# Seven graph layers by half groups, with the node's own term added inside the dense sum

### What does this kernel compute?

```python
# GCN, three times
h2 = h * deg_inv_sqrt[:, None]
agg = segment_sum(h2[src], dst)
agg = (agg + h) * deg_inv_sqrt[:, None]      # h is the node's own term
h = relu(agg @ W.T)
# LightGCN, three times
x = segment_sum(norm[:, None] * x[src], dst); out = out + x
# GIN, once
agg = segment_sum(x[src], dst)
h = relu(((1.0 + eps) * x + agg) @ W1.T + b1)
h = h @ W2.T + b2
```

### What does the change do?

All seven layers are unrolled in ticks of half a chunk. Outputs are made by half groups (7 tiles, 14 halves per layer); `rT`, `xc`, `sq`, `tmp`, `hb` have half their width. The own term is split into fp16 high and low halves on VectorE (`own`); for dense targets it is added in the PSUM bank of the dense sum by matmuls against a scaled unit matrix, for the gathered targets it starts `tail`. `hT`, `hst`, `WT`, `G1T` and the transposes are gone. Tail sums stand at fixed ticks over the whole layer and reach into the next one by 16, 12, 8, 6, 5, 4 and 3 ticks. The result is stored by halves. The placement matrix is still one operation of 128x1024 for a batch.

```diff
+LATE = [16, 12, 8, 6, 5, 4, 3]
+def tail_tick(n, e):
+    return TICKS * n + LATE[n] + -(-(270 + 101 * (e + 1)) // 36)
+def output_tick(n, h):
+    if h < DENSE_HALVES:
+        return TICKS * n + (2 * LAYER_CHUNKS if h == DENSE_HALVES - 1 else 24 * (h // 2) + (20 if h % 2 == 0 else 24))
+    return tail_tick(n, HALF_NEEDS[h] - 1) + 1
...
 # SyncE
+                for c in range(SLOTS):
+                    load(0, c)
+                for h in range(H_OUT):
+                    store(0, h)
+                for tick in range(LAST_TICK):
+                    for n, h in OUTPUTS_AT.get(tick - 3, ()):
+                        store(n + 1, h)
+                    n, c = divmod(tick // 2 + SLOTS, LAYER_CHUNKS)
+                    if tick % 2 and n < LAYERS:
+                        load(n, c)
...
 # VectorE, ahead of the first layer
-                with dve.Fori(0, GROUPS) as g:
-                    norm(ch, at, h[:, at, :], g + 1)
-                    split(nc, ch, scaled(ch, h[:, at, :], inv1, g), table[0][:, at, :], sq[:, :, :]).then_inc(S["input"], 1)
+                for h in range(H_OUT):
+                    norm(h, hb[:, :, :], h + 1)
+                    give_table(0, h, scaled(hb[:, :, :], inv1, h))
+                    give_own(0, h, hb[:, :, :])
...
 # TensorE, end of a dense sum
+                    if second and own_too:
+                        pe.wait_ge(S["own"], own_index(n, h) + 1)
+                        for k in range(first // P, (first + BC - 1) // P + 1):
+                            lo, hi = max(first, k * P), min(first + BC, k * P + P)
+                            last = mm(ps_a[:, b, lo - first:hi - first], own[:, k, :], unit16[:, 1, lo - k * P:hi - k * P], start=False, stop=(hi == first + BC))
...
+                def turn_own(n, h):
+                    pe.wait_ge(S["own"], own_index(n, h) + 1)
+                    for i, part in enumerate(own_pieces):
+                        pe.wait_ge(S["begun"], owns_before(n, h) + i)
+                        for j, t in enumerate(range(part.start, part.stop)):
+                            last = mm(ps_t[:, 2, j * P:(j + 1) * P], own[:, HN * h + t, :], unit16[:, 0, :], start=True, stop=True)
+                        last.then_inc(S["own_up"], 1)
...
 # TensorE, output of a GCN tile
-                            mm(o, sums_of(g, t * P, P), WHL[n][:, :], start=True, stop=False)
-                            last = mm(o, hT[:, at], WT[n][:, :], start=False, stop=True)
+                            last = mm(o, sums_of(h, t * P, P), WHL[n][:, :], start=True, stop=True)
```

More of the change, by code:

```diff
@@ L1225, with own_tick, outputs_in_order @@
 NORMS = [2, 5]
+H_OUT = 2 * GROUPS
+HN = GT // 2
+HC = HN * P
+DENSE_HALVES = DENSE_UNITS * UC // HC
+LAYER_CHUNKS = len(PARTS) * (BANKS * FULL + MIXED_BANKS)
+LAYER_BANKS = BANKS * FULL + MIXED_BANKS
+TICKS = 2 * LAYER_CHUNKS
+OWN = [n for n, k in enumerate(KINDS) if k != LIGHT]
+LATE = [16, 12, 8, 6, 5, 4, 3]
[5 more added lines that the diff above has]
+    return tail_tick(n, HALF_NEEDS[h] - 1) + 1
+def own_tick(n, h):
+    if n == 0:
+        return 17 + h - DENSE_HALVES
+    return output_tick(n - 1, h) + 5
+def outputs_in_order(n):
+    return sorted(range(H_OUT), key=lambda h: (output_tick(n, h), h))
+OUTPUT_RANK = [{h: r for r, h in enumerate(outputs_in_order(n))} for n in range(LAYERS)]
+TAILS_AT, OUTPUTS_AT, ENDS_AT, OWNS_AT = ({} for _ in range(4))
+for _n in range(LAYERS):
+    for _e in range(TAIL_GROUPS):
+        TAILS_AT.setdefault(tail_tick(_n, _e), []).append((_n, _e))
+    for _h in outputs_in_order(_n):
+        OUTPUTS_AT.setdefault(output_tick(_n, _h), []).append((_n, _h))
+    if _n in OWN:
+        for _h in range(DENSE_HALVES, H_OUT):
+            OWNS_AT.setdefault(own_tick(_n, _h), []).append((_n, _h))
+LAST_TICK = max(max(TAILS_AT), max(OUTPUTS_AT)) + 1
 def dense(nc, T, A_units, w, out, G):
@@ L1259, in dense @@
         ps_a = c.enter_context(nc.psum_tensor("ps_a", [P, BANKS, 512], F32))
-        ps_t = c.enter_context(nc.psum_tensor("ps_t", [P, 4, 512], F32))
-        ps_w = ps_t[:, 3, 256:256 + W]
-        S = G["signals"]
+        ps_t = c.enter_context(nc.psum_tensor("ps_t", [P, 3, 512], F32))
+        ps_w = c.enter_context(nc.psum_tensor("ps_w", [P, 512], F32))[:, 0:W]
+        S = dict(G["signals"])
+        S.update({n: sem("d_" + n) for n in "own own_up begun".split()})
         a_in = [sem(f"d_a_in{i}") for i in range(SLOTS)]
         row_in = [sem(f"d_row_in{i}") for i in range(TAIL_RING)]
[L1265 to L1269, removed]
+        wide = [P, HN, D]
         slot_tiles = [sum(tail_tiles(e) for e in range(s, TAIL_GROUPS, TAIL_RING)) for s in range(TAIL_RING)]
+        own_pieces = [slice(0, 4), slice(4, HN)]
         blk = c.enter_context(nc.Block())
@@ L1277, in only_if_regular, with tiles_of, output_index, input_index @@
                 program(eng)
[L1279 to L1283, removed]
+        def tiles_of(h):
+            return slice(HN * h, HN * h + HN)
+        def output_index(n, h):
+            return H_OUT * n + OUTPUT_RANK[n][h]
+        def input_index(n, h):
+            return H_OUT * n + (OUTPUT_RANK[n - 1][h] if n else h)
+        def chunk_of(c):
+            if c < len(PARTS) * BANKS * FULL:
+                g, j = divmod(c, CHUNKS)
+                return g, j // BANKS, j % BANKS
+            j = c - len(PARTS) * BANKS * FULL
+            return FULL, j // MIXED_BANKS, j % MIXED_BANKS
+        def banks_done(n, h):
+            return LAYER_BANKS * n + min(2 * h + 2, LAYER_BANKS)
+        def own_index(n, h):
+            return H_OUT * OWN.index(n) + (OUTPUT_RANK[n - 1][h] if n else h)
+        def owns_before(n, h):
+            return 2 * ((H_OUT - DENSE_HALVES) * OWN.index(n) + h - DENSE_HALVES)
         @blk.sync
@@ L1309, in store @@
[L1309 to L1334, removed]
@@ L1336, in regular, with load @@
-                sp.wait_ge(S["input"], GROUPS * (LAYERS + 1))
+                def load(n, c):
+                    g, part, b = chunk_of(c)
+                    k0, k1 = PARTS[part]
+                    use = LAYER_CHUNKS * n + c
+                    if use >= SLOTS:
+                        sp.wait_ge(S["eaten"], use + 1 - SLOTS)
+                    block = A_units[(BANKS * g + b) * BU:(BANKS * g + b + 1) * BU, :, k0 // 2:k1 // 2, :].rearrange("u p k c -> p u k c")
+                    sp.dma_start(ring[:, use % SLOTS, :, 0:(k1 - k0) // 2, :], block).then_inc(a_in[use % SLOTS], 16)
@@ new lines, in regular @@
+                for c in range(SLOTS):
[8 more added lines that the diff above has]
+                        load(n, c)
+                for tick in range(LAST_TICK - 3, LAST_TICK):
+                    for n, h in OUTPUTS_AT.get(tick, ()):
+                        store(n + 1, h)
@@ L1386, in take_sums @@
[L1386 to L1390, removed]
[L1391 to L1393 removed]
+                def take_sums(n, c):
+                    g, part, b = chunk_of(c)
+                    if part == len(PARTS) - 1:
+                        act.wait_ge(S["eaten"], LAYER_CHUNKS * n + c + 1)
+                        nc.scalar.mul(agg[:, BC * b:BC * b + BC], ps_a[:, b, 0:BC], 1.0 / CODE).then_inc(S["agg_out"], 1)
@@ L1399, in help_output @@
                     if n in NORMS:
[L1400 to L1409, removed]
-                    take_turned(n, 0)
-                    take_sums(n, 0)
-                    with act.Fori(1, FULL) as g:
-                        help_output(n, g - 1)
-                        take_turned(n, g)
-                        take_sums(n, g)
-                    help_output(n, FULL - 1)
-                    take_turned(n, FULL)
-                    take_sums(n, FULL)
@@ L1419, in regular @@
-                last_two(LAYERS - 1)
+                        root(H_OUT * (1 + NORMS.index(n)) + OUTPUT_RANK[n][h] + 1)
+                for h in range(H_OUT):
+                    root(h + 1)
+                for tick in range(LAST_TICK):
+                    n, c = divmod(tick // 2, LAYER_CHUNKS)
+                    if tick % 2 and n < LAYERS:
+                        take_sums(n, c)
+                    for n, h in OWNS_AT.get(tick, ()):
+                        begin_tail(n, h)
+                    for n, h in OUTPUTS_AT.get(tick, ()):
+                        help_output(n, h)
@@ L1509, in gin @@
-                def gin(ch, n, g, at, to):
-                    for b in range(2):
-                        half_at = bass.ds(g * GT + b * half, half)
-                        last = nc.vector.tensor_tensor(x_sb[:, half_at, :], got(n, g, b), x_sb[:, half_at, :], ALU.add)
-                        if b:
-                            last.then_inc(S["input"], 1)
-                        else:
-                            last.then_inc(S["read"], 1)
-                bodies = [{GCN: gcn_last if n in NORMS else gcn, LIGHT: light_last if n in NORMS else light, GIN: gin}[kind] for n, kind in enumerate(KINDS)]
@@ L1547, in add, with norm, give_table @@
-                def add(n, e):
```

(174 more changed lines are left out.)

336 lines of the change are left out of this document (106 added, 230 removed).

### What did one profiled run look like?

One profiled execution on the slowest core, in us unless ns is written; L12 is line 12 of the kernel. 1 busy time (PEld: TensorE's weight loads), 2 busy tenths in 40 slices (PEclk: granted clock), 3 DMA queues, 4 the chain that ended last, 5 costly groups with the idle time before them and its releaser, 6 DMA issues.

```text
span 6084.4 us, 101062 instructions
## 1 busy us (share of the span) xinstructions
PE 5521.8 (91%) x34747; PEld 2992.5 (49%) x34747; DVE 3123.4 (51%) x7169; ACT 1321.4 (22%) x2558; POOL 4028.4 (66%) x3996
## 2 busy tenths in 40 slices
PE   3599999999999997499989989998998998998997
PEld 1344444444444444255655555554554554554554
DVE  7699999999999996521221223232122212222111
ACT  4345555454544543000000000000000000000000
POOL 4177777777777773167657747747776775775664
PEclk8599999999999998699999999999999999999998
DMA  6244444444444444488878878887987997897885
GB/s 195 74 145 145 142 145 147 144 143 147 145 147 143 144 142 105 137 284 292 276 239 283 289 239 285 281 266 261 306 295 261 298 300 251 296 296 250 269 268 162
DMA packets 795596, 1313.70 MB, mean 216 GB/s; under 512 B 235071, under 2 KB 266624, under 8 KB 794704
## 3 DMA queue, kind: packets, MB, share of 16 engines
q1 hardware_dynamic: 666078, 1122.65, 55.2%
q0 software_dynamic: 128032, 186.02, 11.8%
q10 hardware_dynamic: 1106, 0.26, 0.0%
HBM read 1139.48 MB, written 169.12 MB: 215 GB/s over the span
## 4 chain that ended last, share of the span: by engine, by line
PE 27%; POOL 20%; issue 7%; DMA 3%; DVE 2%; SPq 0%; DVEq 0%; ACT 0%
PE ps_a L1609 22%; POOL got_rows L1358 20%; DMA got_rows<-layer_rows,tail_plan 2%; PE ps_t L1701 1%; PE ps_t L1700 1%; PE ps_t L1621 1%; PE ps_t L1703 1%; DMA layer_rows<-table 1%; PE ps_t L1646 1%; PE ps_t L1684 0%; PE ps_t L1705 0%; PE ps_t L1685 0%; DVE normal L141 0%; DVE normal L129 0%; DVE normal L130 0%
## 5 line engine op out<-in xcount | busy, mean ns | idle before, releaser
L1358 POOL DMA_INDIRECT got_rows<-layer_rows,tail_plan x2373 | 2355.7, 993 | 1319.2 <-issue 714.3
L1609 PE MATMUL ps_a<-ring,table 128*128 128x448 fp8e4 x15092 | 2955.0, 356 | 87.2 <-DVE table L142 43.1
L1609 PEld LDWEIGHTS ps_a<-ring,table 128*128 128x128 f16 x15092 | 1475.9, 99 | 1436.4 <-issue 98.7
L713 POOL DMA_INDIRECT gathered<-u_source,plan x1568 | 1596.8, 1018 | 607.7 <-issue 595.5
L1553 DVE TENSOR_TENSOR tail<-tail,ps_t 128x128 f32 x301 | 86.9, 289 | 1953.3 <-PE ps_t L1621 1809.5
L930 PE MATMUL ps_m<-x_sb,M_sb 128*64 128x512 f32 x2352 | 800.4, 611 | 0.0
L834 DVE TENSOR_TENSOR x_sb<-ps_b,u 128x1024 f32<-128x1024 f32 x588 | 688.9, 1211 | 22.4 <-PE ps_b L920 21.2
L740 ACT CAST unit<-ps_c 128x490 uint16<-128x490 f32 x924 | 531.9, 576 | 705.4 <-PE ps_c L895 694.0
L821 DVE TENSOR_SCALAR lane_hot<-iota_n,lane,worth 128x128 f16<-128x128 f16 x2002 | 641.5, 321 | 0.0
L1391 ACT ACTIVATE agg<-ps_a 128x448 f32<-128x448 f32 x154 | 83.8, 544 | 2381.9 <-PE ps_a L1609 2381.9
L822 DVE TENSOR_SCALAR cell_hot<-iota_n,cell 128x246 f16<-128x246 f16 x2002 | 591.7, 296 | 0.0
(11 more groups left out here) (224 smaller groups left out, 3989.8 us busy)
## 6 DMA issues: line engine op xcount, KB each, us to landing
ring<-counts SPq DMA_DIRECT2D x308, 1792.0 KB
ring<-counts SPq DMA_DIRECT2D x154, 1904.0 KB
counts<-unit SPq DMA_DIRECT2D x154, 784.0 KB
dst_all<-targets_in_ring SPq DMA_DIRECT2D x196, 256.0 KB
got_rows<-layer_rows,tail_plan POOLq DMA_INDIRECT x2373
gathered<-u_source,plan POOLq DMA_INDIRECT x1568
layer_rows<-table SPq DMA_DIRECT2D x49, 448.0 KB
window<-u_target SPq DMA_DIRECT2D x392, 32.0 KB
```

What stands on the lines that cost most here:

```text
L713: pool.indirect_dma_start(gathered[q][:, i, :], None, Us, bass.IndirectOffsetOnAxis(ap=T["plan"][:, at:at + 1], axis=0)).then_inc(S[f"rows ...
L1358: pool.indirect_dma_start(got_rows[s][:, i, :], None, G["tables"][n % 2], bass.IndirectOffsetOnAxis(ap=T["tail_plan"][:, at:at + 1], axis= ...
L1609: last = mm(ps_a[:, b, 0:BC].rearrange("p (u c) -> p u c", u=BU), table[n % 2][:, k, :], cells, start=(k == 0), stop=(k == TILES - 1))
```

### What were the times without the change?

| | before |
|---|---|
| time, median of 3 runs | 6066.83 us (6066.72 to 6074.78) |
| profiled execution: its own time, its span | 6086.17 us, 6084.4 us |
| PE busy over the span | 5521.8 us (91%) |
| POOL busy over the span | 4028.4 us (66%) |
| DVE busy over the span | 3123.4 us (51%) |
| granted TensorE clock, mean | 0.96 |

### Did it help?

| | before | after |
|---|---|---|
| time, median of 8 runs | 6075.25 us (6066.72 to 6083.08) | 5934.15 us (5927.88 to 5942.05) |
| span of the profiled execution | 6084.4 us | 5934.8 us |
| PE busy | 5521.8 us | 5397.6 us |
| POOL busy | 4028.4 us | 4033.8 us |
| DVE busy | 3123.4 us | 3304.3 us |

Gains and costs of the experiments are given against the kernel that each edit was made in.

What follows compares the result with a forecast made beforehand. The prediction took TensorE as the limit within a layer, with TensorE waiting where layers meet, and GpSimd nearly the limit after the change. Terms 93 + 90 + 40 - 35 = 188 us off 6067 gave about 5880 us, range 5800 to 5960.

Steps and rivals of the forecast that it cites:

- Within a layer TensorE is the limit: Inside each layer TensorE's work sets the time; only where layers meet does TensorE wait, for last gathers, outputs, store, first gathers.
- Work taken from TensorE, 93 us net: On TensorE, own products (88 us) and transposes (about 45 us) go, short matmuls and turned halves add 40 us: 93 us faster.
- Waits for rows and the low clock, 90 us: Tail sums running across layer ends remove most of 140.9 us of TensorE waiting for gathered rows, and low clock: 90 us faster.
- The end, 40 us: After the last tail sum, 61 us shrink to about 20, with one half and a small store left: 40 us faster.
- The start, 35 us lost: First norm on VectorE, by halves with the own split, takes 112 against 77 us before the ring's fourth load: 35 us slower.
- The way to the slower side: Fixed ticks make TensorE wait a microsecond for rows in nearly each of 301 batches: about 6120 us; chance of slower 0.04.

### Why was the prediction right, and where it was off?

The prediction was a time of 5880 us with a range from 5800 to 5960 us; the kernel took 5934 us, 141 us less than before where 188 us less were forecast. Direction and range held. The main cause of the outcome is that the gap between the last gather of a layer and the first of the next shrank: six gaps took 297 us before and 184 us after, 112 of the 150 us by which the profiled spans differ. Two things in the gap got shorter. The last tail sum of a layer stands closer behind the last gather in TensorE's program: summed over the six gaps this wait went from 137 to 73 us. And the output and the split of the last targets are made for 7 tiles instead of 14, with no second products: from the last tail sum to the issue of the store it was 117 us and is 69 us. The store itself gave nothing, 43 and 42 us. That the gap sets the time is shown by moving the last tail sum of layers 0 to 5 two half-chunks sooner and nothing else: the six gaps lost 33 us together and the time 26 us. That TensorE's work alone does not set it is shown by putting 66 us of it back, for which the kernel took only 21 us more, and 66 us more once half of the gathers had been left out.

*"Within a layer TensorE is the limit."* Wrong for both kernels, and it is behind the term that made the forecast too good, the waits below. With half the gathers (each gathered tile used twice) and TensorE's work unchanged, the kernel before took 5928 us and the kernel after 5793 us, 151 and 141 us less. A LightGCN layer of the kernel before, at 484 us, was 441 us of gathers and a gap of 43 us. A TensorE that was busy for 458 of a LightGCN layer's 484 us hid this: it stood idle for only 26 us, while the next layer's rows could be fetched only 43 us after the last gather.

*Work taken from TensorE, 93 us net.* The pieces were sized well: 131 us away (392 second products of 0.224 us, 28 groups of transposes of 1.53 us) and some 35 us added (88 groups of matmuls against the unit matrix of 0.2 us each, 12 turned halves of 1.45 us each with a wait for ScalarE in the middle). But such a sum isn't a gain of time. In the old order, leaving out all of the own term on TensorE gave 111 us for 131 us of work: 38 us in the gaps (three of them went from 57 to 43 us), 35 us in the stretches of gathering, where GpSimd had waited for TensorE to free slots, and 36 us in the last layer. In the new order two thirds of such work fall into waits: 66 us put back cost 21 us.

*Waits for rows and the low clock, 90 us.* This is the term that was mis-sized. The waits for rows went from 140.9 us to 109.9 us, 31 us less, and not away. The prediction had seen that GpSimd comes near the limit, "some 455 to 460" us for a layer, just at TensorE's 460. Measured were 467 to 480 us from first gather to first gather in layers 1 to 5, because the gap, put at 17 to 22 us beside 438 us of gathers, is 27 to 37 us. At the end of layer 0, 9.7 us of it pass from the last gather to the last tail sum (5.0 us once that sum stands two half-chunks sooner), and 8.8 us from the issue of the store to the next gather. TensorE's own need, read with half the gathers, was near the estimate: 455 to 457 us for a whole GCN layer and 448 to 451 us for a LightGCN layer. So the gap, not TensorE's work, is what was sized wrongly, and it makes the gathers the limit instead of a tie. Of the clock, the granted mean over 2600 to 5500 us rose from 0.98 to 0.99; what that gave in time was not separated.

*The end, 40 us.* Right: 61.2 us from the last full tail sum among dense matmuls to the end became 25.5 us, 36 us less.

*The start, 35 us lost.* Right in sum: the dense matmuls start for good at 2591.5 us instead of 2558.6, 33 us later. The reason was half right. The first norm with its splits takes 119 us up to the last table write instead of 76, which is 43 us and not 35, but began 9 us earlier in this execution. A half takes 8.66 us, where 8 were estimated; the own split, three operations of 0.62 us in each of 14 halves, is 26 of the 43 us.

Put together in the prediction's own terms, 96 us of work, 31 us of waits and 36 us at the end, less 33 us at the start, make 130 us, against 141 us measured and 150 us between the profiled spans; the rest has no term. That the time came near this sum is partly luck: the same terms, read as gains of time one by one, were off wherever an experiment tried them, 131 us of work for 111 us and 66 us for 21 us.

*The way to the slower side, a wait in nearly each of 301 batches, 6120 us.* It came in small part: 64 waits in 301 batches, 1.7 us each on average, 110 us where 290 were feared. In the first layer GpSimd even waits 44.5 us for TensorE.

*Split over the parts of the change.* The own term moved into the dense sum and the new order act on the same gap. The three gaps behind GCN layers were 57 us, 43 to 45 us with the own term left out on TensorE in the old order, and 27 to 32 us in the kernel after; the three behind LightGCN layers, which have no own term, went from 40 to 43 us to 28 to 37 us by the new order alone. Of the two parts of the gaps that shrank by 63 and 48 us, leaving out the own term in the old order took 29 and 10 us. In the old order the first alone is worth at most 111 us (its replacement's cost left out); 30 us of the 141 remain for the order, and that is with the 33 us that the start loses already taken off. How the 141 us divide in the reverse sequence wasn't run, as the new order was not built with the transposes.

### What carries over to other kernels?

Where each layer gathers from what the layer before has stored, write down the chain: gathers, last sum, output, store, first gather. Its sum is a floor for the layer whatever TensorE's busy share says, and a test of it is to halve the gathers with all else unchanged. When it is the floor, work taken from the busy engine pays in part only, above all where it stood in the gap. Look first at what stands in the gap merely by its place in a program: moving the last batch's sum two half-chunks sooner, by an edit of two lines, gave 26 us. The gap is no constant, though: with half the gathers it grew to between 52 and 60 us in the kernel after, since the last sums kept their places in TensorE's program.

### What did the hardware show that was not expected?

The last store of a layer takes as long for half the rows: issued at 3077.7 us with 448 KB, it let the first gather go at 3086.4, 8.7 us later; with 224 KB it was 3087.7 and 3096.5, 8.8 us. Over the six gaps the step took 4.0 to 8.7 us with 448 KB (42.9 us in all) and 3.2 to 8.8 us with 224 KB (41.8 us in all). Splitting a transfer in halves didn't shorten this step of the gap. Both stand behind loads of the ring with 1792 KB each; whether that is why wasn't tested.

A cast on VectorE takes as long for half the elements. The groups of the first norm, before and after:

```profile
L140 DVE CAST table<-tmp 128x896 f32 x7 | 4.4, 627 | 1.0 <-DVE tmp L1448 0.2
```

```profile
L1499 DVE TENSOR_TENSOR tmp<-hb,inv 128x448 f32<-128x448 f32 x14 | 8.8, 625 | 0.5
...
L136 DVE CAST table<-tmp 128x448 f16<-128x448 f32 x14 | 8.7, 620 | 0.5
```

The product of two tensors fell from 1092 to 625 ns with half the width, the cast from 627 to 620 ns. The Trainium skill, in "VectorE: DVE Perf Modes", section "What auto-detection actually checks", says that an operation with one source takes the mode with both read ports only if the outermost non-unit dimensions of source and destination are both even or equal. Here the destination has 14 tiles before and 7 after, and the source is one run of 896 or 448 elements, if it is taken as one dimension; by that rule the cast of 14 tiles has the mode and that of 7 has not, and the trace agrees. Ahead of layer 0 there are four such operations of 0.62 us for each of 14 halves, 35 us, where there were two of 0.63 us for each of 7 groups, 9 us; they make part of what the start loses.
